# A decoder block on one core: input products of the scan on VectorE, sums over the states on TensorE

**Trace summary.** One profiled execution on the slowest core, in us unless ns is written; L12 is line 12 of the kernel. 1 busy time (PEld: TensorE's weight loads), 2 busy tenths in 40 slices (PEclk: granted clock), 3 DMA queues, 4 the chain that ended last, 5 costly groups with the idle time before them and its releaser, 6 DMA issues.

```text
span 576.3 us, 4046 instructions
## 1 busy us (share of the span) xinstructions
PE 332.0 (58%) x960; PEld 130.7 (23%) x960; DVE 380.0 (66%) x586; ACT 202.7 (35%) x322; POOL 230.2 (40%) x159
## 2 busy tenths in 40 slices
PE   5420245105756855386666751956938718987785
PEld 0000001002312312243222220422313304432331
DVE  4799992908988766397989482898996415711222
ACT  3640042400225366021353572032533620465423
POOL 3486761801867644023496252063674100110000
PEclk9665575555588887596997966698879866999679
DMA  7643035230320623120211713022200110000000
GB/s 219 286 155 124 22 107 223 59 114 42 117 74 1 234 102 127 47 73 3 108 58 36 291 48 132 2 75 73 75 18 29 36 78 0 3 20 0 0 1 18
DMA packets 10561, 46.53 MB, mean 81 GB/s; under 512 B 2768, under 2 KB 4752, under 8 KB 6032
## 3 DMA queue, kind: packets, MB, share of 16 engines
q1 hardware_dynamic: 10544, 46.34, 21.7%
HBM read 42.76 MB, written 3.38 MB: 80 GB/s over the span
## 4 chain that ended last, share of the span: by engine, by line
PE 28%; DVE 25%; issue 23%; DMA 9%; POOL 8%; ACT 5%; SPq 1%; DVEq 1%; POOLq 0%; ACTq 0%
DVE hst L635 12%; DMA qs<-q_parts 6%; DVE bbar L630 5%; PE psM L902 5%; PE psU L889 4%; PE psS L831 3%; DVE hc L643 3%; POOL hpair L442 2%; PE psH L871 2%; DVE mx L685 2%; PE psU L871 2%; POOL ub L436 2%; PE psG L899 2%; POOL hpair L446 1%; PE psY L792 1%
## 5 line engine op out<-in xcount | busy, mean ns | idle before, releaser
L442 POOL TENSOR_TENSOR hpair<-hc 128x512 f32<-128x512 f32 x32 | 47.0, 1469 | 173.1 <-DVE hc L643 173.1
L436 POOL TENSOR_TENSOR ub<-bcb,xcur 128x512 f32<-128x512 f32 x64 | 99.7, 1574 | 39.1 <-DVE xcur L625 28.2
L635 DVE TENSOR_TENSOR_SCAN hst<-abar,bbar 128x512 f32<-128x512 f32 x64 | 109.2, 1706 | 0.2
L685 DVE TENSOR_REDUCE mx<-psS 128x3 f32<-128x462 f32 (+1 forms) x96 | 53.2, 580 | 62.8 <-PE psS L831 61.5
L831 PE MATMUL psS<-ks,qs 72*128 72x154 bf16 x256 | 39.9, 287 | 91.7 <-issue 39.8
L630 DVE SCALAR_TENSOR_TENSOR bbar<-abar,ub 128x512 f32<-128x512 f32 x64 | 84.6, 1322 | 8.1 <-ACT abar L504 5.9
L533 ACT ACTIVATE pt<-psS 128x512 f32<-128x512 f32 x80 | 47.6, 595 | 82.8 <-PE psS L860 45.0
L792 PE MATMUL psY<-hpair,W 128*128 128x512 f32 x32 | 26.2, 913 | 73.7 <-POOL hpair L446 73.7
L643 DVE SCALAR_TENSOR_TENSOR hc<-hst,rA,bcb 128x512 f32<-128x512 f32 x64 | 58.5, 914 | 0.1
L831 PEld LDWEIGHTS psS<-ks,qs 72*128 72x128 bf16 x256 | 24.9, 118 | 134.0 <-issue 89.3
L563 ACT ACTIVATE gl<-psU,W 128x512 f32<-128x512 f32 x32 | 22.0, 686 | 91.1 <-PE psU L889 90.9
(11 more groups left out here) (133 smaller groups left out, 440.4 us busy)
## 6 DMA issues: line engine op xcount, KB each, us to landing
bcb<-bc_rows SPq DMA_DIRECT2D x32, 1024.0 KB, 4.9
qs<-q_parts SPq DMA_DIRECT2D x12, 384.0 KB
q_parts<-qp SPq DMA_DIRECT2D x12, 128.0 KB, 1.7
ks<-k_parts SPq DMA_DIRECT2D x4, 360.0 KB
W<-in_pack SPq DMA_DIRECT2D x1, 1417.5 KB, 10.0
out_T<-dtall SPq DMA_DIRECT2D x4, 256.0 KB, 2.0
xall<-in_xT SPq DMA_DIRECT2D x1, 768.0 KB, 6.9
k_parts<-kpall SPq DMA_DIRECT2D x4, 120.0 KB, 2.0
```

The costliest lines, as they stand in the source:

```text
L436: pool.tensor_tensor(ub[:, i % 4, :], bcb[:, k % N_BC, r, :], xcur[:, :], ALU.mult).then_inc(u_done, 1)
L442: pool.tensor_tensor(hpair[:, i % 2, :], hc[:, 2 * i % 4, :], hc[:, (2 * i + 1) % 4, :], ALU.add).then_inc(pair_done, 1)
L635: nc.vector.tensor_tensor_scan(hst[:, i % 2, :], abar[:, i % N_ABAR, :], bbar[:, i % 2, :], 0.0, ALU.mult, ALU.add).then_inc(h_done, 1)
L685: nc.vector.tensor_reduce(mx[:, tile, h0:h1], psS[i % 2][:, 0:(h1 - h0) * MC].rearrange("p (h m) -> p h m", m=MC), AX.X, ALU.max).then_inc ...
```

**Timings so far.**

| | us |
|---|---|
| median of 3 runs (lowest, highest) | 576.11 (575.48, 577.22) |
| the profiled execution: span of its instructions | 576.3 |
| VectorE busy | 380.0 (66%) |
| TensorE matmul busy | 332.0 (58%) |
| GpSimd busy | 230.2 (40%) |
| ScalarE busy | 202.7 (35%) |

**Computes.**

```python
BC = x @ W_in + b_in
Bm, Cm = BC[..., :N], BC[..., N:]                      # N = 16 states
dt = clip(softplus((x @ W_dt1 + b_dt1) @ W_dt2 + b_dt2), 1e-7, 1e6)
tmp = A * dt[..., None]
A_bar = exp(tmp)
B_barX = expm1(tmp) / tmp * dt[..., None] * Bm[:, :, None, :] * x[..., None]
h[t] = A_bar[t] * h[t-1] + B_barX[t]                   # along the 512 tokens
y = sum(h * Cm[:, :, None, :], axis=-1) + D * x
x = layernorm(x + y)
```

**Change tried.**

`u` moves from GpSimd to VectorE. The factor 1/A leaves `hc`, which becomes a plain product, and goes into 16 diagonal 128x128 matrices that GpSimd makes once at the start. The additions on GpSimd are gone: TensorE multiplies each state's product by its diagonal matrix and accumulates all 16 in PSUM, 64 such matmuls in the kernel where there were 16. The tiles for `a_bar` go from 8 to 6.

```diff
-N_ABAR = 8
+N_ABAR = 6
...
-        add(1, ahead + U_LAG, "pool", "u", n)
-        add(1, (-1 if n == 0 else ABAR_AT + ABAR_LAG * n) if n < 8 else max(ahead, ST_AT - 0.5), "act", "a_bar", n)
+        add(1, SCAN_AT[n - 1] - 0.05 if n else -2.5, "dve", "u", n)
+        add(1, (-1 if n == 0 else ABAR_AT + ABAR_LAG * n) if n < N_ABAR else max(ahead, ST_AT - 0.5) if n >= 8 else ahead, "act", "a_bar", n)
...
-        if n % 2:
-            add(1, t + PAIR_LAG, "pool", "pair", n // 2)
-        if n % 4 == 3:
-            add(1, t + Y_LAG, "pe", "y", n // 4)
+        add(1, t + Y_LAG, "pe", "y", n)
...
-        hpair = sb("hpair", [128, 2, L])
+        diag = sb("diag", [128, N, 128])
...
+            pool.wait_ge(inv_done, 2)
+            for n in range(N):
+                pool.tensor_scalar(diag[:, n, :], ident, rA[:, n:n + 1], None, ALU.mult).then_inc(diag_set, 1)
...
-                        pool.tensor_tensor(ub[:, i % 4, :], bcb[:, k % N_BC, r, :], xcur[:, :], ALU.mult).then_inc(u_done, 1)
...
-                        pool.tensor_tensor(hpair[:, i % 2, :], hc[:, 2 * i % 4, :], hc[:, (2 * i + 1) % 4, :],
-                                           ALU.add).then_inc(pair_done, 1)
-                        if i % 2:
-                            pool.wait_ge(pair_done, nth(p, i, N // 2))
-                            pool.tensor_tensor(hpair[:, 0, :], hpair[:, 0, :], hpair[:, 1, :], ALU.add).then_inc(quad_done, 1)
...
+                    elif t == "u":
...
+                        nc.vector.tensor_tensor(ub[:, i % 4, :], bcb[:, k % N_BC, r, :], xcur[:, :], ALU.mult).then_inc(u_done, 1)
...
-                        wait_earlier(dve, pair_done, p, i // 2, N // 2, 2)
-                        nc.vector.scalar_tensor_tensor(out=hc[:, i % 4, :], in0=hst[:, i % 2, :], scalar=rA[:, i:i + 1],
-                                                       in1=bcb[:, k % N_BC, 2 + r, :], op0=ALU.mult, op1=ALU.mult).then_inc(hc_done, 1)
+                        wait_earlier(dve, y_mm, p, i, N, 4)
+                        nc.vector.tensor_tensor(hc[:, i % 4, :], hst[:, i % 2, :], bcb[:, k % N_BC, 2 + r, :],
+                                                ALU.mult).then_inc(hc_done, 1)
...
-                        pe.wait_ge(quad_done, nth(p, i, N // 4))
+                            pe.wait_ge(diag_set, N)
+                        pe.wait_ge(hc_done, nth(p, i, N))
...
-                        mm(psY[:, :], ident, hpair[:, 0, :], start=(i == 0), stop=(i == N // 4 - 1)).then_inc(y_mm, 1)
+                        mm(psY[:, :], diag[:, i, :], hc[:, i % 4, :], start=(i == 0), stop=(i == N - 1)).then_inc(y_mm, 1)
```

More of the change, by code:

```diff
@@ L57 @@
 SCAN_AT = (3, 8.0, 16, 22, 27, 31.7, 34.5, 37, 39.3, 41.5, 43.8, 46, 48.3, 50.2, 52.7, 55.2)
-U_LAG, PAIR_LAG, Y_LAG = -1.3, 2.5, 4.3
+Y_LAG = 1.2
 ABAR_AT, ABAR_LAG = 2.6, 0.6
@@ L284, in decoder_block @@
             "w0_loaded w1_loaded w2_loaded x0_loaded xr_loaded c_loaded stored")
-        consts_set, sel_set, inv_done, zeroed, parts_zeroed, q_zeroed, ones_set = sems(
-            "consts_set sel_set inv_done zeroed parts_zeroed q_zeroed ones_set")
+        consts_set, sel_set, inv_done, zeroed, parts_zeroed, q_zeroed, ones_set, diag_set = sems(
+            "consts_set sel_set inv_done zeroed parts_zeroed q_zeroed ones_set diag_set")
         z1_mm, z1_done, z2_mm, z_done, zabs_done, zexp_done, zlog_done, dtr_done, dt_done = sems(
@@ L291, in decoder_block @@
         bc_stored = [sem(f"bc_stored{q}") for q in range(B)]
-        cur_done, s1_done, pair_done, quad_done, y_mm = sems("cur_done s1_done pair_done quad_done y_mm")
+        cur_done, s1_done, y_mm = sems("cur_done s1_done y_mm")
         bc_landed = [sem(f"bc_landed{k}") for k in range(N_BC)]
@@ L428, in walk @@
                 for t, i, batch, before in step_tasks("pool", p, b, c):
[L429 to L435, removed]
-                        pool.tensor_tensor(ub[:, i % 4, :], bcb[:, k % N_BC, r, :], xcur[:, :], ALU.mult).then_inc(u_done, 1)
[L437 to L441, removed]
-                        pool.tensor_tensor(hpair[:, i % 2, :], hc[:, 2 * i % 4, :], hc[:, (2 * i + 1) % 4, :],
-                                           ALU.add).then_inc(pair_done, 1)
-                        if i % 2:
-                            pool.wait_ge(pair_done, nth(p, i, N // 2))
-                            pool.tensor_tensor(hpair[:, 0, :], hpair[:, 0, :], hpair[:, 1, :], ALU.add).then_inc(quad_done, 1)
-                    elif t == "ctx":
+                    if t == "ctx":
                         pool.wait_ge(c_loaded, 16)
@@ L625, in walk @@
                         nc.vector.tensor_copy(xcur[:, :], xall[:, bass.ds(p, 1), :]).then_inc(cur_done, 1)
+                    elif t == "u":
+                        if i == 0:
+                            dve.wait_ge(cur_done, nth(p))
+                        k, r = divmod(i, 2)
+                        dve.wait_ge(bc_landed[k % N_BC], landed(p, k))
+                        nc.vector.tensor_tensor(ub[:, i % 4, :], bcb[:, k % N_BC, r, :], xcur[:, :], ALU.mult).then_inc(u_done, 1)
                     elif t == "bbar":
@@ L641, in walk @@
                         dve.wait_ge(bc_landed[k % N_BC], landed(p, k))
-                        wait_earlier(dve, pair_done, p, i // 2, N // 2, 2)
-                        nc.vector.scalar_tensor_tensor(out=hc[:, i % 4, :], in0=hst[:, i % 2, :], scalar=rA[:, i:i + 1],
-                                                       in1=bcb[:, k % N_BC, 2 + r, :], op0=ALU.mult, op1=ALU.mult).then_inc(hc_done, 1)
+                        wait_earlier(dve, y_mm, p, i, N, 4)
+                        nc.vector.tensor_tensor(hc[:, i % 4, :], hst[:, i % 2, :], bcb[:, k % N_BC, 2 + r, :],
+                                                ALU.mult).then_inc(hc_done, 1)
                     elif t == "s1":
-                        dve.wait_ge(y_mm, nth(p, N // 4 - 1, N // 4))
+                        dve.wait_ge(y_mm, nth(p, N - 1, N))
                         nc.vector.scalar_tensor_tensor(out=lnin[0][:, :], in0=xcur[:, :], scalar=onepD[:, :], in1=psY[:, :],
```

**After the run.** New time over old: 0.9622, so faster.

The changed kernel takes 555.19 us in the median (554.77 to 556.12, 4 runs) against 576.66 us before (575.48 to 578.15, 4 runs), a ratio of 0.9622 with a 95% interval from 0.9594 to 0.9649. The profiled execution's span is 553.6 us, against 576.3 us before.

The account below looks back on a forecast made before the run. VectorE was taken to set the pace in the scan stage. From 576 us, 16 us for the first stretch and 24 us for the other three batches came off, giving 536 us; the forecast was 537 us, range 517 to 560 us.

Parts of the forecast that it names:

- Its mechanism: Scan stage: VectorE and GpSimd hold each other up; undisturbed, scan and multiply save 1.14 us a state.
- its first term: First scan stretch, batch 0 with no other batch beside it: 74 us now, 58 us after, so 16 us less.
- its second: Other three batches: 8 us less each, from 7.5 us on VectorE, shorter sums and freer GpSimd, TensorE taking some back.
- The lengths: VectorE's scan at 1.22 us, multiply and input product at 0.67 us each; a state 0.47 us shorter.
- The way to end slower: TensorE's fixed order: new matmuls wait for VectorE, attention and expert matmuls behind; about 633 us, chance of slower 0.10.

**Why the prediction was right, and which term was too large.**

The prediction was 537 us (its sum gives 536) with a range of 517 to 560 us, and the kernel took 555.19 us. Its mechanism was right, its first term, the scan of batch 0 alone, came out in part by luck, and its second, the three later batches, was more than three times too large.

**Main cause.** The kernel became faster mainly because GpSimd stopped holding up VectorE. About two thirds of the gain between the two profiled executions, 15.5 of 22.7 us, came in the first stretch, where the scan of batch 0 runs alone up to its layer norm. With 28 GpSimd multiplications added there, as many instructions as the change had taken away, into tiles that nobody waits for there, VectorE was busy 26.8 us longer in that stretch, 0.96 us for each of them, the stretch took 86.6 us instead of 65.0, and the kernel ran at 0.9992 of the time before instead of 0.9622. The Trainium skill's page "SBUF — State Buffer", section "Who interferes with whom", says that a VectorE instruction with two inputs in SBUF contends with a GpSimd instruction that reads SBUF. The 1.7 us instead of 0.7 us of such instructions beside GpSimd agrees with it. For the later steps, where the scan runs beside other batches, this was not tested by itself.

**The lengths.** The prediction put scan and multiply at 1.22 and 0.67 us once GpSimd is quiet, and the input product at 0.67 us. Over the whole kernel they now take 1.230, 0.762 and 0.728 us in the mean. The last two came out longer, but the output product, whose gain was not in the sum, fell from 0.914 to 0.718 us, so that a state is 0.50 us shorter on VectorE, close to the 0.47 predicted, in part by luck.

**The first stretch.** It was to lose 16 us, and it lost 15.5 of 80.5 us up to the first layer norm's write. The agreement is in part luck. VectorE's last scan came 11.9 us earlier and the sum behind it was ready another 1.8 us sooner, 13.7 us in all; 1.9 us more are the layer norm's, through TensorE's clock, and were not in the sum. Nor did VectorE set the pace alone there, as the prediction assumed: with 15 of the 16 state matmuls of each batch left out the stretch took 60.4 us instead of 65.0.

**The later batches.** This is the step that failed. Each was to lose 8 us, 24 us in all; they lost 0.3 us and then about 3.5 us each, 7.2 in all. VectorE did save there what was predicted, 6.8 to 9.4 us of busy time a step against 7.5. The sum then let its saving shorten the step one for one and set TensorE's new matmuls down as work that falls "mostly where it has idle time". But in TensorE's fixed order each one waits for VectorE's product, with attention and expert matmuls of other batches behind it. Before, TensorE waited for the inputs of its state sums 10.7, 8.5 and 10.4 us in these steps, now 18.2, 16.2 and 17.6 us. The change had chosen that place itself: it plans each matmul 1.2 units of `plan()` behind its scan where the kernel before planned each of its four 4.3 units behind a scan, and the prediction did not look at it. With the same matmuls only placed at 4.3 again the later steps took 329.5 us instead of 344.4, 22.1 us less than before the change, close to the 24 predicted, and the kernel ran at 0.9357 of the time before. With 15 of the 16 matmuls of each batch left out, the later steps took 330.8 us, no less: it was mostly their place that cost, about 15 us, and by the medians of the two kernels their work there cost some 3 us, with executions of one kernel 4 us apart. Two things stay open. The matmuls placed later also ran at a higher granted clock (0.86 instead of 0.81 in the step of batch 2, where TensorE was busy 8.0 us less with the same instructions), and how much of the 15 us is the waits and how much the clock was not separated. With the matmuls left out the clock was lower than with them, so their work is priced together with what the clock took.

**The way to end slower.** The prediction named the matmuls' waits in TensorE's order as the strongest way to a loss, but carried them in the sum only as "some". They did come, and took back about two thirds of the later gain.

**A rival that carries little.** GpSimd still has the subtractions that split the row maxima of the attention. The first of them, which lies on the chain that ended last, now takes 3.04 us in the mean instead of 1.52. With these subtractions moved to VectorE the kernel ran at 0.9558 of the time before, its later steps 3.8 us shorter in all.

**What to carry to other kernels.**

An instruction moved from GpSimd to VectorE may cost less than it seems, since here the two held each other up: price VectorE by the shortest instruction of its kind beside an idle GpSimd, not by the mean. When a sum moves to an engine with a fixed order, its work and its place are two costs; look what stands behind each new wait, and plan the instruction for the time when its input is sure to be there. Read the gain stage by stage: in the later steps VectorE's saving of 6.8 to 9.4 us shortened the step by 0.3 to 3.5 us only.

**What the runs showed of the hardware.**

**The blocking goes both ways, and a GpSimd instruction can lose many times in a row.** In the changed kernel a subtraction of 8x512 on GpSimd that took 1.15 us in the median before the change once lasted 5.16 us. It started 0.04 us after one two-input instruction of VectorE; five more, each started after it, ran at their usual lengths (0.65 to 1.21 us) ahead of it, and it ended 1.1 us after VectorE came to one that reads PSUM and only one tile of SBUF. VectorE's next two-input instruction then took 1.03 instead of 0.68 us. The same section of the Trainium skill's page "SBUF — State Buffer" lets the instruction that issues first block the other, and exempts, outside its two-port modes, VectorE instructions with at most one input in SBUF. The trace agrees with the exemption and with the first of the blocks. By the order of their starts it does not agree for the five that followed: having started before them did not give the subtraction its turn.

**The layer norm behind the state matmuls ran at either level of the clock.** The windows of the first layer norm of before, of the changed kernel, and of the kernel with the matmuls later, with the columns length, busy us of five engines, granted clock, DMA share and GB/s:

```profile
92.00:98.50 6.50, 4.15 (x4) 1.00 (x4) 0.21 (x1) 1.92 (x4) 0.00 (x0) 0.50 0.32 126
```

```profile
78.50:83.00 4.50, 2.25 (x4) 0.59 (x4) 0.09 (x2) 2.12 (x5) 0.00 (x0) 1.00 1.02 431
```

```profile
75.00:81.50 6.50, 4.15 (x4) 1.00 (x4) 0.19 (x2) 1.94 (x4) 0.00 (x0) 0.50 0.47 186
```

The same four matmul instructions take 4.15 us at 1.2 GHz and 2.25 us at 2.4 GHz. In the changed kernel they follow a TensorE that worked without a gap of more than a microsecond for the 8 us before; in the kernel before they follow one that was busy 4.25 of 12 us. With the matmuls placed later the clock fell again, although TensorE was busy 9.21 of the 13 us before; why it did there is not settled.
